# Splitting the second graph weights inside the first attention, and reordering the routing arithmetic, in a graph-network and mixture-of-experts kernel

### What does this kernel compute?

```python
x = x + gnn(layernorm(x), edge_index, ...)
x = x + ffn(layernorm(x)[None], ...)[0]

def gnn(x, ...):            # 625 x 768
    h = gat_conv(x, W1, heads=4, out_ch=256)      # 625 x 1024
    h = relu(layer_norm(h, g1, be1)) + (x @ Wr1 + br1)
    h1 = h
    h = gat_conv(h, W2, heads=1, out_ch=768)      # starts with h @ W2, W2 is 1024 x 768
    return layer_norm(h, g2, be2) + (h1 @ Wr2 + br2)

def ffn(x, ...):
    x = x + causal_attention(ln(x)) @ Wp + bp
    h2 = ln(x)
    w, sel = top_k(h2 @ Wg, 1)                    # one of 8 experts for each token
    y = relu(h2 @ W1[sel] + b1[sel]) @ W2[sel] + b2[sel]   # 768 -> 3072 -> 768
    return x + y
```

### What was edited?

The conversion of `W2` into its two parts moves from behind the first attention into it, in two halves of 3,072 columns: ScalarE's at its steps 7 and 11, VectorE's one step later. Four half products of `x @ Wr1` move from steps 8, 15, 17, 19 to 8, 13, 15, 18, and one early residual tile moves to another buffer. Behind the attention, VectorE's program takes the low part of the first transposed tile ahead of the last residual sum. In the routing, the ids of the first block are written as soon as they can be, the table of blocks and `routed` come ahead of the positions of the tokens, the positions of all five tiles are found by three instructions and no longer by two for each tile, and the low part of the first tokens follows at once.

```diff
 EARLY_RES2 = 2
-RES1_HALVES = {8: (1, 0), 15: (1, 1), 17: (2, 0), 19: (2, 1)}
+SPLIT_AT = (7, 11)
+RES1_HALVES = {8: (1, 0), 13: (1, 1), 15: (2, 0), 18: (2, 1)}
 NORM_ORDER = (("res2", 2), ("hT", 0), ("res2", 3), ("hT", 1), ("V", 0), ("hT", 2), ("res2", 4), ("hT", 3), ("V", 1),
...
         res1 = v3(A(4, 0, T * HC, P), T)
-        res1_early = [low[0:P, TW + 4 * N:TW + 4 * N + HC], T_[0:P, KD * N:KD * N + HC], A(0, KH * D // 2, HC, P)]
+        res1_early = [low[0:P, TW + 4 * N:TW + 4 * N + HC], T_[0:P, KD * N:KD * N + HC], A(2, T * HC, HC, P)]
         assert 4 * N + HC <= XW and KD * N + HC <= TW
...
-            sp.wait_ge(g_low, 1)
+            sp.wait_ge(g_low, 2)
             sp.dma_start(v3(staged, KH), g_Wr2.rearrange("(k p) n -> p k n", p=128)).then_inc(wr2g_in, 16)
...
-            sp.wait_ge(g_low, 2)
+            sp.wait_ge(g_low, 3)
             load_heads(staged[:, 0:KD * D], Wv, wv_in)
...
-            def graph_high(loaded, high_low):
+            def graph_high(loaded, high_low, columns=slice(0, KH * D)):
                 act.wait_ge(loaded, 16)
-                act.activation(high_low[0], staged, ACT.Copy, scale=SCALE_UP).then_inc(g_high, 1)
+                act.activation(high_low[0][:, columns], staged[:, columns], ACT.Copy, scale=SCALE_UP).then_inc(g_high, 1)
...
                 if layer == 2:
-                    graph_high(w2g_in, w2_parts)
                     for t in range(T):
...
                         copy(("res1", 0), res1_early[0], place(("res1", 0), HC, P))
+                    if layer == 1 and i in SPLIT_AT:
+                        q = SPLIT_AT.index(i)
+                        graph_high(w2g_in, w2_parts, slice(q * KH * D // 2, (q + 1) * KH * D // 2))
                     if layer == 1 and i - 2 in RES1_HALVES:
...
+            def graph_low(n, high_low, columns=slice(0, KH * D)):
+                dve.wait_ge(g_high, n)
+                dve.scalar_tensor_tensor(out=high_low[1][:, columns], in0=staged[:, columns], scalar=SCALE_UP,
+                                         in1=high_low[0][:, columns], op0=ALU.mult, op1=ALU.subtract).then_inc(g_low, 1)
+
             def graph_attention(layer, heads, width, agg, bias_row, behind=None):
...
                         dve.reciprocal(rinv[:, q], rsum[:, q]).then_inc(inverted, 1)
+                    if layer == 1 and i - 1 in SPLIT_AT:
+                        q = SPLIT_AT.index(i - 1)
+                        graph_low(q + 1, w2_parts, slice(q * KH * D // 2, (q + 1) * KH * D // 2))
                     if layer == 2 and i == 3:
...
-            def graph_low(n, high_low):
-                dve.wait_ge(g_high, n)
-                dve.scalar_tensor_tensor(out=high_low[1], in0=staged, scalar=SCALE_UP, in1=high_low[0], op0=ALU.mult,
-                                         op1=ALU.subtract).then_inc(g_low, 1)
-
             def residual_row(t):
...
                 residual_row(t)
-            graph_low(1, w2_parts)
             for t in range(3):
                 join_residual(t)
-            for t in range(3, T):
-                residual_row(t)
-                join_residual(t)
-            for t in range(3):
+            residual_row(3)
+            join_residual(3)
+            residual_row(4)
+            h1T_low(0)
+            join_residual(4)
+            for t in (1, 2):
                 h1T_low(t)
-            graph_low(2, wr2_parts)
+            graph_low(3, wr2_parts)
             for t in range(3, T):
...
             was_emptied(dve, ("gate", T - 1))
+            def tokens_low(b):
+                dve.wait_ge(hthi_ok, b + 1)
+                dve.tensor_tensor(ht[1], turned, ht[0], ALU.subtract).then_inc(ht_ok, 1)
+
             def by_token(ap, n=E):
...
                                               op0=ALU.is_gt, op1=ALU.add))
+            done(dve, ("ids0",))
+            emptied_by(("ids0",), dve.tensor_scalar(ids_first, place(("ids0",), 1), float(NOWHERE), None, ALU.add))
+            was_emptied(dve, ("ids0",))
+            dve.sem_inc(ids0_ok, 1)
             link(dve.tensor_scalar(active, nblk, 0.0, None, ALU.is_gt))
...
             link(dve.tensor_tensor(order, active_sum, active, ALU.subtract))
-            link(dve.tensor_scalar(base8, start, float(BR), None, ALU.mult))
-            done(dve, ("ids0",))
-            ins = dve.tensor_scalar(ids_first, place(("ids0",), 1), float(NOWHERE), None, ALU.add)
-            emptied_by(("ids0",), ins)
-            was_emptied(dve, ("ids0",))
-            dve.sem_inc(ids0_ok, 1)
-            for t in range(T):
-                link(dve.tensor_tensor(cum[:, t, :], cum[:, t, :], base8, ALU.add))
-                link(dve.tensor_tensor_reduce(junk8, cum[:, t, :], sel[:, t, :], 1.0, 0.0, ALU.mult, ALU.add,
-                                              pos_f[:, t:t + 1]))
-
-            link(dve.tensor_tensor(reached, by_token(pos_f, NB + 1), spread(first_rows, (P, T, NB + 1), 2), ALU.is_ge))
-            link(dve.tensor_reduce(block_of, reached[:, :, 1:NB + 1], AX_X, ALU.add))
-            link(dve.scalar_tensor_tensor(out=row_in, in0=block_of, scalar=float(-BR), in1=pos_f, op0=ALU.mult, op1=ALU.add))
-            for t in range(T):
-                dve.tensor_scalar(row_hot[:, t, :], iota128, row_in[:, t:t + 1], None, ALU.is_equal)
-            link(dve.tensor_tensor(here, reached[:, :, 0:NB], reached[:, :, 1:NB + 1], ALU.subtract))
-            dve.tensor_tensor(here16, here, by_token(token_id, NB), ALU.mult).then_inc(spots_ok, 1)
-
             def over(ap, keep):
...
             link(dve.tensor_tensor(match, match, prod, ALU.mult))
-            done(dve, ("ids",))
-            emptied_by(("ids",), dve.tensor_scalar(ids_f, place(("ids",), NB), float(NOWHERE), None, ALU.add))
-            was_emptied(dve, ("ids",))
-            dve.tensor_copy(ids_all[:, 1:NB + 1], ids_f).then_inc(ids_ok, 1)
             for q, what in enumerate((iota8, order)):
...
             dve.tensor_copy(nblocks, nblk_sum[0:1, E - 1:E]).then_inc(routed, 1)
+            dve.sem_inc(hid_relu, 2)
+            link(dve.tensor_scalar(base8, start, float(BR), None, ALU.mult))
+            link(dve.tensor_tensor(cum[:, 0:T, :], cum[:, 0:T, :], spread(base8, (P, T, E), 2), ALU.add))
+            link(dve.tensor_tensor(sel, sel, cum[:, 0:T, :], ALU.mult))
+            link(dve.tensor_reduce(pos_f, sel, AX_X, ALU.add))
+            link(dve.tensor_tensor(reached, by_token(pos_f, NB + 1), spread(first_rows, (P, T, NB + 1), 2), ALU.is_ge))
+            link(dve.tensor_reduce(block_of, reached[:, :, 1:NB + 1], AX_X, ALU.add))
+            link(dve.scalar_tensor_tensor(out=row_in, in0=block_of, scalar=float(-BR), in1=pos_f, op0=ALU.mult, op1=ALU.add))
+            for t in range(T):
+                dve.tensor_scalar(row_hot[:, t, :], iota128, row_in[:, t:t + 1], None, ALU.is_equal)
+            link(dve.tensor_tensor(here, reached[:, :, 0:NB], reached[:, :, 1:NB + 1], ALU.subtract))
+            dve.tensor_tensor(here16, here, by_token(token_id, NB), ALU.mult).then_inc(spots_ok, 1)
+
+            done(dve, ("ids",))
+            emptied_by(("ids",), dve.tensor_scalar(ids_f, place(("ids",), NB), float(NOWHERE), None, ALU.add))
+            was_emptied(dve, ("ids",))
+            dve.tensor_copy(ids_all[:, 1:NB + 1], ids_f).then_inc(ids_ok, 1)
+            tokens_low(0)
             dve.wait_ge(routed, 1)
-            dve.sem_inc(hid_relu, 2)
             def turn_in(b):
...
                 ins.then_inc(turned_ok, 1)
-
-            def tokens_low(b):
-                dve.wait_ge(hthi_ok, b + 1)
-                dve.tensor_tensor(ht[1], turned, ht[0], ALU.subtract).then_inc(ht_ok, 1)
...
             dve.sem_inc(y_cp, 1)
-            expert_blocks(dve, low_part, 2, tokens_low, block_steps, block_end)
+            expert_blocks(dve, low_part, 2, None, block_steps, block_end)
...
                 by_x0(t)
-            pe.wait_ge(g_low, 1)
+            pe.wait_ge(g_low, 2)
...
                     by_h1("xl2", t - 1, w2_parts)
-            pe.wait_ge(g_low, 2)
+            pe.wait_ge(g_low, 3)
             by_h1("res2", 0, wr2_parts, 0, BANK, False)
...
             def early_residuals():
```

### What did one profiled run look like?

One profiled execution on the slowest core, in us unless ns is written; L12 is line 12 of the kernel. 1 busy time (PEld: TensorE's weight loads), 2 busy tenths in 40 slices (PEclk: granted clock), 3 DMA queues, 4 the chain that ended last, 5 costly groups with the idle time before them and its releaser, 6 DMA issues.

```text
span 1121.6 us, 19089 instructions
## 1 busy us (share of the span) xinstructions
PE 1042.5 (93%) x6181; PEld 651.5 (58%) x6182; DVE 741.3 (66%) x1334; ACT 564.8 (50%) x754; POOL 157.0 (14%) x175
## 2 busy tenths in 40 slices
PE   5999889997999999989989499999999999999997
PEld 3555557764775775556767345555555555555554
DVE  6667767786547764269976698931119898989511
ACT  2667755530451343168843477721118787777311
POOL 2000000040003531054001201100102020302000
PEclk9999999998999999989999599999999999999999
DMA  8300030004507400030014599950007999999200
GB/s 306 104 0 0 1 113 1 1 1 154 126 1 153 81 6 1 1 109 3 2 61 128 214 388 322 390 214 14 24 0 284 386 362 371 373 363 387 84 17 3
DMA packets 92263, 155.60 MB, mean 139 GB/s; under 512 B 36507, under 2 KB 36587, under 8 KB 92214
## 3 DMA queue, kind: packets, MB, share of 16 engines
q1 hardware_dynamic: 89814, 149.20, 38.5%
q0 software_dynamic: 2400, 5.77, 1.4%
HBM read 153.21 MB, written 7.77 MB: 144 GB/s over the span
## 4 chain that ended last, share of the span: by engine, by line
PE 74%; DVE 13%; issue 5%; DMA 3%; ACT 3%; POOL 1%; DVEq 1%; SPq 0%; ACTq 0%; POOLq 0%
PE psum L1493 31%; PE psum L1742 17%; PE psum L1717 16%; DMA low<-in_L_ffn_W_dram 2%; DVE area L1355 2%; PE psum L1481 2%; PE psum L1531 2%; PE psum L1726 2%; DVE smalls L999 1%; PE psum L1632 1%; DVE area L1326 1%; PE psum L1713 1%; DVE area L1086 1%; ACT area L889 1%; ACT low L896 1%
## 5 line engine op out<-in xcount | busy, mean ns | idle before, releaser
L1493 PE MATMUL psum<-area,low 128*125 128x512 f16 (+4 forms) x1116 | 249.3, 384 | 9.9 <-DVE low L1197 6.0
L1355 DVE TENSOR_TENSOR area<-low,area 128x1536 f16<-128x1536 f32 x144 | 246.0, 1754 | 13.4 <-ACT area L948 13.2
L1717 PE MATMUL psum<-area,low 128*128 128x512 f16 x972 | 220.3, 381 | 0.0
L1742 PE MATMUL psum<-area,low 128*128 128x384 f16 x1296 | 219.3, 328 | 0.0
L948 ACT ACTIVATE area<-low 128x1536 f16<-128x1536 f32 x138 | 200.3, 1484 | 37.6 <-DMA low<-in_L_ffn_W_dram 28.8
L1493 PEld LDWEIGHTS psum<-area,low 128*125 128x125 f16 (+2 forms) x1116 | 144.2, 142 | 105.7 <-issue 59.9
L1493 PE MATMUL psum<-area 125*128 125x64 f16 (+10 forms) x1452 | 195.6, 289 | 9.0 <-DVE area L1326 6.0
L1742 PEld LDWEIGHTS psum<-area,low 128*128 128x128 f16 x1296 | 127.0, 98 | 80.9 <-issue 1.7
L1493 PEld LDWEIGHTS psum<-area 125*128 125x128 f16 (+3 forms) x1452 | 126.8, 122 | 60.8 <-DVE area L1326 12.4
L1717 PEld LDWEIGHTS psum<-area,low 128*128 128x128 f16 x972 | 95.2, 98 | 113.7 <-issue 2.5
L959 ACT ACTIVATE low<-psum 128x512 f32<-128x512 f32 x54 | 31.9, 591 | 158.7 <-PE psum L1717 155.7
(11 more groups left out here) (235 smaller groups left out, 1147.8 us busy)
## 6 DMA issues: line engine op xcount, KB each, us to landing
low<-in_L_ffn_W_dram SPq DMA_DIRECT2D x144, 768.0 KB, 8.2
area<-in_L_gnn_W_dram SPq DMA_DIRECT2D x2, 3072.0 KB, 12.0
area<-in_L_gnn_Wr_dram SPq DMA_DIRECT2D x2, 3072.0 KB, 15.6
low<-in_x_dram SPq DMA_DIRECT2D x10, 336.0 KB
area<-in_L_ffn_Wv_dram SPq DMA_DIRECT2D x6, 384.0 KB, 6.3
area<-in_L_ffn_Wq_dram SPq DMA_DIRECT2D x6, 384.0 KB, 6.9
area<-in_L_ffn_Wk_dram SPq DMA_DIRECT2D x6, 384.0 KB, 6.1
area<-in_L_ffn_Wp_dram SPq DMA_DIRECT2D x2, 1152.0 KB, 6.8
```

The lines of the kernel that those rows point to most:

```text
L1355: dve.tensor_tensor(low_, raw_view(u), high_, ALU.subtract).then_inc(low_ok, 1)
L1493: ins = pe.matmul(place(name)[0:parts, at:at + w], left(q), right(q)[:, at:at + w], start=(q == 0), stop=(q == k - 1))
L1717: ins = pe.matmul(psum[:, (c % 2) * BANK:(c % 2 + 1) * BANK], ht[x_][:, k, :], w1_s[c][w_][:, k, :], start=False, stop=(k == KD - 1 and x_ ...
L1742: ins = pe.matmul(psum[:, (4 + q) * BANK:(4 + q) * BANK + D // 2], hidT[c % 2][x_][:, j, :], w2_s[c][w_][:, j, q * D // 2:(q + 1) * D // 2 ...
```

### How fast was the old version?

| | us |
|---|---|
| median of 3 runs | 1123.75 (1120.61 to 1124.71) |
| the profiled execution's own time | 1123.52 |
| its span | 1121.6 |
| PE busy in the span | 1042.5 (93%) |
| DVE busy in the span | 741.3 (66%) |
| ACT busy in the span | 564.8 (50%) |
| PE / DVE / ACT busy, 150 to 241 us (first attention) | 83.3 / 69.9 / 49.8 of 91 |
| PE / DVE / ACT busy, 241 to 270 us (to the second graph product) | 23.0 / 28.1 / 4.1 of 29 |
| PE / DVE / ACT busy, 606 to 654 us (gate, routing, first block) | 31.4 / 32.3 / 24.4 of 48 |

### What happened to the run time?

New time over old: 0.9955, so close to no change.

| | before | after |
|---|---|---|
| median (runs) | 1120.97 us (8) | 1116.78 us (8) |
| lowest to highest | 1119.60 to 1125.25 | 1114.23 to 1119.80 |
| ratio, 95% interval | | 0.9955 (0.9942 to 0.9969) |
| the profiled execution, its span | 1123.52, 1121.6 | 1119.80, 1117.8 |

The change makes the kernel 0.45% faster, about 5.0 us by the ratio (3.5 to 6.5); the two medians are 4.2 us apart. The three runs of before known at the start had a median of 1123.75; with five more it is 1120.97. The profiled execution of the changed kernel is the slowest of its eight, so positions in the trace tell where time went, and the ratio tells how much.

The account below looks back on a forecast made before the run. The prediction took two stretches where TensorE waits for VectorE, the end of the first attention and the routing: 7.3 - 1.5 + 2.2 = 8.0 us, 7 kept, giving 1116.5 us, between 1111.5 and 1121.5.

Parts of the forecast that it names:

- two steps of the routing: Routing: first gather can start 1.2 us earlier; first tokens' low part ends near 636.3 us in place of 638.5.
- The wait at the end of the first attention: End of first attention: without the conversion, the first transposed tile's low part is written near 265.1 us, 4.7 us earlier.
- The clock: First 48 matmuls behind that wait: if the short gap no longer lowers the clock, 2.6 us more come back.
- The price of the conversion inside the attention: First attention: pieces of 2.7 us (ScalarE) and 3.3 us (VectorE) mostly fit idle time; 1.5 us charged, moved fillers included.
- The routing: Second stretch: earlier gather and block table, fewer instructions; low part 2.2 us earlier, expert weights and the end following.

### Why was the prediction right, and where it missed?

The prediction said 1116.5 us, between 1111.5 and 1121.5, and 0.70 for faster. The median is 1116.78. The gain was forecast as about 7 us against a median of 1123.75; measured it is 5.0 us (3.5 to 6.5). The direction and its main source were right. The charge for moving the conversion into the attention was too small, 1.5 us where 3.2 came, and two steps of the routing did not come as described.

**The main cause of the gain.** TensorE no longer waits for the conversion of `W2` behind the first attention: its idle time there fell from 5.96 to 1.56 us, and the product behind it, which then ran at full clock, from 10.52 to 8.02 us. With the graph part alone (the split conversion, the moved fillers and the earlier low part, the old routing) the kernel took 0.9953 (0.9937 to 0.9970) of the kernel before; with the new routing alone 0.9988 (0.9974 to 1.0002).

**The wait at the end of the first attention: right.** The step was that VectorE's low part of the first transposed tile would come 4.7 us earlier, since 6.56 us of conversion and the last residual sum stood ahead of it. From the start of the residual products to the first float16 product the kernel before took 28.61 us (241.18 to 269.79) and the changed one 24.03 (244.61 to 268.64): 4.58 us less. The low part now waits for its high part on ScalarE. That it was also put ahead of the last residual sum was not run alone; by the rows it is worth about 0.5 us, an estimate (VectorE idled 0.75 us ahead of it, and the sum takes 1.22 us).

**The clock: right.** The step was that a shorter idle time would keep the clock up and return 2.6 us. The first 48 float16 matmuls took 10.52 us before, after 5.96 us of idling, with a granted clock of 0.51 in the stretch from 269.7 to 275 us, which is the 1.2 GHz level. They take 8.02 us now, after 1.56 us. With six extra instructions put ahead of the low part in VectorE's program, whose result is used nowhere, TensorE idled 5.91 us and the product took 10.54 us, at a clock of 0.50 in its first microsecond, while no transfer ran. The Trainium skill, "TensorE: Matmul & The Clock Gate", section "What's actually happening", says that the array's clock is gated by how busy TensorE has lately been, between 1.2 and 2.4 GHz; the pair of 5.91 and 1.56 us agrees.

**The price of the conversion inside the attention: missed.** The step was that the pieces (3.3 us on VectorE, 2.7 on ScalarE) would mostly fit into VectorE's idle 4.01 us behind a filler product and ScalarE's 1.81 us, at a charge of 1.5 us together with the moved fillers. The attention became 3.43 us longer. A filler product is a half product of `x @ Wr1` that TensorE runs at the end of a step. The parts, from transposes that bound each stretch:

- 0.21 us had been there before the first piece (the transposes of step 4 at 165.32 instead of 165.11).
- The first piece, in VectorE's step 8, costs 0.17 us (165.32 to 193.92, against 165.11 to 193.54). What it delays is due only behind TensorE's filler of step 8. Right behind it VectorE had idled 2.16 us for ScalarE, which the piece took up, and the 4.01 us behind the filler shrank to 3.16.
- The moved fillers give 0.64 us back. The charge for them had the wrong sign: the filler at step 13 hides an idle time of 1.20 us at step 14, and the lighter cover of the last steps leaves 0.25 us open at step 18 (kernel before with the fillers moved and nothing else).
- The second piece costs 3.69 us. VectorE runs it at its step 12, behind which it still owes the attention weights that TensorE's step 13 transposes ahead of its filler. TensorE idled 1.76 us there, and the ten matmuls behind took 4.01 us instead of 2.32, at a granted clock of 0.63 between 202.7 and 207.1 us. Counted from the twelve small products ahead of them, the five transposes that waited start 1.93 us later than with the fillers moved alone (3.22 against 1.29 us) and the filler 3.66 us later (7.67 against 4.01), so about half is the wait and half the lower clock. The load of `Wr2` ran beside the slow ten (DMA share 1.04), but it is not their cause: with the piece one step later, ten such matmuls took 2.32 us at a clock of 1.00 beside the same load (share 1.03 from 208.6 to 211 us).

That the place and not the work is the cost is shown by moving that piece one step later, to where the filler of step 13 covers what it delays: 0.17 us in place of 3.69, and the whole kernel took 0.9910 (0.9893 to 0.9927) of the kernel before, in place of 0.9955. The step of the prediction that failed is the one that took idle time at one step for room at every step: VectorE's 4.01 us lie behind a filler, and behind the step that the second piece was given it had idled 0.31 us, and no filler stood before the results that the piece delayed were due.

**The routing: the size fits, but not by the steps named.** The step was a gain of 2.2 us: a gather 1.2 us earlier, and a low part of the first tokens 2.2 us earlier, with the expert weights and the end following. The low part ended only 1.03 us earlier, counted from the gate's last copy (17.13 against 18.16). From the gate's last copy to the end the traces with the new routing are 2.3 us shorter on average (498.4 against 500.7), with 1.3 us (-0.2 to 2.9) by the timed ratio. The gather was issued 1.24 us earlier, but its rows reached TensorE only 0.09 us earlier (11.48 against 11.57 us from the gate). From its issue to their first use it took 3.00 to 3.16 us in the three traces with the old routing and 3.89 to 4.46 in the four with the new one. It now runs beside weight loads, which is the likely reason, though no run tried it apart: the DMA share was 1.05 from 624 to 626 us and 0.88 from 626 to 628 in the changed kernel; in the kernel before the gather started at 628.91 and the share had fallen to 0.13 from 630 us. Two windows of the changed kernel (length, busy time of PE, PEld, DVE, ACT and POOL, granted clock, DMA share, GB/s):

```profile
624.00:626.00 2.00, 0.00 (x0) 0.00 (x0) 1.60 (x9) 1.51 (x2) 0.81 (x1) 0.50 1.05 389
626.00:628.00 2.00, 0.00 (x0) 0.00 (x0) 1.76 (x8) 0.64 (x1) 0.49 (x1) 0.50 0.88 319
```

What gained, by the traces, was the block table, written ahead of the positions. Before, VectorE finished the table at 636.7 us and then entered the loop, while the high part of the tokens had been ready since 636.6; now the low part starts as soon as the high part is there, 1.03 us sooner. The first expert product, which before started 1.22 us after the low part had ended, now starts 0.35 us after it, so that it comes 1.90 us sooner in all. That the 1.22 us were TensorE's entry into the loop, which needs the table, is read from the program's order; the profile names no wait there. The positions of five tiles in three instructions took 0.69 us instead of 2.05, but this gave the low part nothing: VectorE idled 1.51 us ahead of it, more than the 1.36 us saved. The Trainium skill, "VectorE: DVE Perf Modes", section "The TRN2 errata", says that VectorE instructions that read from SBUF pay a fixed extra time each; the trace agrees: 8 columns took 0.17 us, 40 columns 0.20.

**What the reckoning could not hold.** The forecast started from the median of three runs, 1123.75; with eight it is 1120.97. So that a forecast of 1116.5 met a measured 1116.78 is luck: the change gave 2 us less than was taken for it, and the starting point lay 2.8 us too high.

**What stays open.** The timed interval of the routing alone holds 1.0, so its 1.3 to 2.3 us rest on the traces. The two parts measured alone give 5.3 and 1.3 us, together 6.6 against 5.0 for the whole change; the intervals (3.4 to 7.1, -0.2 to 2.9 and 3.5 to 6.5) are too wide to say whether they add up. Whether the clock behind the second piece would stay up after a shorter wait was not tried.

### What carries over to other kernels?

Work moved off an exposed spot into a pipeline is nearly free only at a step where what it delays is not due at once; find that step in the timeline of every engine (here, where a filler product of 5.3 us came before the delayed results were due, 0.17 us against 3.69 one step earlier). When an idle time of TensorE is shortened, count the product behind it as well: here the idle time gave 4.4 us and the faster clock behind it another 2.5. A transfer that is started earlier need not land earlier (here 1.24 us gave 0.09); look at the DMA share at its new place.

### What did the runs show of the hardware?

The granted clock also fell behind short idle times, and not each time. In the changed kernel ten matmuls took 4.01 us behind an idle time of 1.76 us, while 48 others ran at full clock behind 1.56 us. Ahead of the ten, TensorE had worked on small transposes and products with idle times of 1.22 and 1.76 us; ahead of the 48 stood 20.77 us of products without a break. The 30 transposes at the end of the second attention followed 0.45 us of idling in all seven traces and took 3.59 us in four of them and 5.05 to 5.08 in three. The changed kernel (5.08) and the same kernel with the old routing (3.59) have the same instructions up to there, so one execution of such a row can be 1.5 us off another for no reason of the change.
